# One attention and MoE layer on one core: the logits of the second token quarter moved back, a PSUM bank reassigned, three weight splits moved behind the routing

### What does this kernel compute?

```
xt = x.reshape(T, d)                                    # T = 2048, d = 512
probs = softmax(xt @ Wg)                                # 8 experts
eidx = argmax(probs); gate = probs at eidx
oh = one_hot(eidx, E)
pos = (cumsum(oh, axis=0) * oh).sum(-1) - 1
keep = pos < C                                          # C = 256
xd = zeros(E * C, d).at[eidx * C + pos].set(xt, mode='drop')
h = silu(xd @ W1) * (xd @ W3)                           # H = 704
oe = h @ W2
out = oe at the slot, times gate and keep
shared = silu(xt @ sw1) * (xt @ sw3) @ sw2
return out + shared
```

### Which lines change?

Token tile 15 is turned into bank 4 in place of bank 7, and that turn waits for the 13th read of `x1_bank` by VectorE (token tile 12, also in bank 4) in place of the 12th. `logits(1)` stands behind the last of the projections and `turn_x1(11)`, where it stood behind the projection of tile 12; the wait for its copy ahead of `turn_x1(12, NT)` is gone. On ScalarE the copy of these logits moves behind `root(3)`. On both ScalarE and VectorE the three splits of `FIRST[0]`, which are `conv(13, 3)`, `conv(2, 0)` and `conv(2, 1)`, stood behind step 0 and ahead of the routing, and now stand behind the routing and ahead of step 1.

```
     def x1_bank(t):
 
-        return bank[(2, 3, 5, 6, 7)[t % 5] if t < NT // 2 else (2, 5, 2, 5, 4, 5, 3, 7)[t - NT // 2]]
+        return bank[(2, 3, 5, 6, 7)[t % 5] if t < NT // 2 else (2, 5, 2, 5, 4, 5, 3, 4)[t - NT // 2]]
...
                 elif t >= NT // 2:
-                    pe.wait_ge(sem("x1_lo"), (6, 8, 9, 10, 10, 12, 12, 12)[t - NT // 2])
+                    pe.wait_ge(sem("x1_lo"), (6, 8, 9, 10, 10, 12, 12, 13)[t - NT // 2])
                 turn(x1_bank(t), rows(t)).then_inc(sem("x1_t"), 1)
...
             project(t)
-            if t == 12:
-                logits(1)
             turn_x1(t - 4, t - 3)
+        logits(1)
         pe.wait_ge(sem("y_done"), NT - 2)
         up(0, 0, 0, 512, tokens(0))
         logits(2)
-        pe.wait_ge(sem("lg_ev"), 2)
         turn_x1(12, NT)
...
         root(2, 8, 12)
         take_logits(0)
         conv(13, 0, 0, None)
-        take_logits(1)
         x1_hi(8, 12)
         root(3, 12, NT)
+        take_logits(1)
         conv(13, 1, 0, None)
         conv(13, 2, 0, None)
         take_logits(2)
         x1_hi(12, NT)
         step(0, 0, 512)
         take_logits(3)
-        for kind, cc in FIRST[0]:
-            conv(kind, cc, 0, None)
         ac.wait_ge(sem("rt_d"), 1)
         ACTV(r3["ex"][:], r3["d"][:], ACT.Exp).then_inc(sem("rt_ex"), 1)
         ac.wait_ge(sem("xd_zero"), 16 * (len(ZERO_HALVES) + 1))
         for c in range(FC):
             if c:
                 step(c, 0, 512)
-            for kind, cc in FIRST.get(c, ()) if c else ():
+            for kind, cc in FIRST.get(c, ()):
                 conv(kind, cc, 0, None)
...
         conv(13, 2, 0)
         x1_rest(12, NT)
         step(0, 0, 512)
-        for kind, cc in FIRST[0]:
-            conv(kind, cc, 0)
...
         for c in range(FC):
             if c:
                 step(c, 0, 512)
-            for kind, cc in FIRST.get(c, ()) if c else ():
+            for kind, cc in FIRST.get(c, ()):
                 conv(kind, cc, 0)
         add_shared(0, 0)
```

### What does the profiler show before the change?

How to read it: one execution, slowest core, us unless ns; L and a number is a source line. 1 busy time by engine, 2 the same in 40 slices (tenths; PEclk the granted TensorE clock), 3 DMA queues, 4 the chain that set the end, 5 groups by cost and what they waited for, 6 DMA issues and landing times.

```text
span 1056.1 us, 16114 instructions
## 1 busy us (share of the span) xinstructions
PE 1028.7 (97%) x5570; PEld 721.7 (68%) x5570; DVE 725.8 (69%) x1207; ACT 553.1 (52%) x986; POOL 529.7 (50%) x293
## 2 busy tenths in 40 slices
PE   6999999999999999999999999999999999999996
PEld 5877556465564655545545568788899999998884
DVE  4549877878788888887888568723666666664164
ACT  3311565656666665665665663512465666663126
POOL 2200688988888988889988863140000000004500
PEclk9999999999999999999999999999999999999999
DMA  8944431444316253241353456362377777765604
GB/s 272 320 123 153 114 98 51 117 95 120 101 51 159 53 139 81 65 116 36 88 177 110 140 160 199 90 214 60 111 213 224 213 224 222 235 202 113 100 1 159
DMA packets 159606, 145.76 MB, mean 138 GB/s; under 512 B 39906, under 2 KB 123106, under 8 KB 159281
## 3 DMA queue, kind: packets, MB, share of 16 engines
q1 hardware_dynamic: 152656, 128.64, 43.9%
q0 software_dynamic: 6144, 15.94, 5.5%
q10 hardware_dynamic: 736, 0.30, 0.1%
HBM read 84.71 MB, written 35.68 MB: 114 GB/s over the span
## 4 chain that ended last, share of the span: by engine, by line
PE 89%; DVE 5%; ACT 2%; DMA 2%; issue 1%; SPq 0%; ACTq 0%; DVEq 0%
PE bank L835 19%; PE bank L993 13%; PE bank L1006 12%; PE bank L941 12%; PE bank L1143 10%; PE bank L929 8%; PE bank L1051 4%; PE bank L901 3%; PE bank L1018 3%; PE bank L842 2%; DVE mx L1654 1%; DMA raw<-in_L_ffn_W_dram 1%; PE bank L1120 1%; DVE w2lo L1795 1%; PE bank L874 1%
## 5 line engine op out<-in xcount | busy, mean ns | idle before, releaser
L1383 ACT ACTIVATE prob<-bank 128x512 f32<-128x512 f32 x512 | 289.7, 597 | 188.3 <-PE bank L993 179.9
L1654 DVE TENSOR_REDUCE mx<-bank 128x1 f32<-128x512 f32 x512 | 324.9, 679 | 75.6 <-PE bank L941 72.5
L769 POOL TENSOR_TENSOR psum<-psum,prob 128x1024 f32<-128x1024 f32 x156 | 366.8, 2388 | 0.0
L993 PE MATMUL bank<-Qs,Ks 97*128 97x512 f32 x512 | 208.7, 424 | 0.9 <-DMA Qs<-mrow 0.9
L941 PE MATMUL bank<-Ks,Qs 96*128 96x512 f32 x512 | 184.5, 405 | 3.1 <-DVE mx L1654 1.3
L993 PEld LDWEIGHTS bank<-Qs,Ks 97*128 97x128 f32 x512 | 94.2, 188 | 106.4 <-ACT prob L1383 74.3
L814 POOL DMA_DIRECT2D oe_d<-oe_sb x16 | 8.7, 546 | 250.2 <-ACT oe_sb L1521 249.2
L1006 PE MATMUL bank<-prob,V 128*32 128x512 f32 x1024 | 131.4, 602 | 0.0
L941 PEld LDWEIGHTS bank<-Ks,Qs 96*128 96x128 f32 x512 | 97.0, 189 | 48.9 <-DVE mx L1654 21.8
L769 POOL TENSOR_TENSOR psum<-prob,prob 128x1024 f32<-128x1024 f32 x32 | 76.1, 2396 | 62.7 <-ACT prob L1383 33.9
L929 PE MATMUL bank<-xThi,Wsl 128*128 128x512 f32 x256 | 98.4, 396 | 0.8 <-DVE plane_klo L1644 0.8
(11 more groups left out here) (258 smaller groups left out, 2065.4 us busy)
## 6 DMA issues: line engine op xcount, KB each, us to landing
raw<-in_L_ffn_W_dram SPq DMA_DIRECT2D x120, 256.0 KB, 3.5
Ks<-plane_khi SPq DMA_DIRECT2D x64, 128.0 KB, 2.6
Qs<-plane_qhi SPq DMA_DIRECT2D x64, 128.0 KB, 2.3
raw<-in_L_ffn_sw_dram SPq DMA_DIRECT2D x30, 256.0 KB, 3.6
xdi<-xd_d SPq DMA_DIRECT2D x16, 257.0 KB, 4.3
xin<-in_L_attn_x_dram SPq DMA_DIRECT2D x16, 256.0 KB, 5.1
v_d<-v_sb POOLq DMA_DIRECT2D x16, 256.0 KB, 3.8
Ks<-plane_klo SPq DMA_DIRECT2D x32, 128.0 KB, 2.6
```

What stands on the lines that cost most here:

```text
L769: po.tensor_tensor(psum[:, pr], (prob[0] if kc == 1 else psum)[:, pr], prob[kc % RING][:, pr], ALU.add).then_inc(sem("sum_done"), 1)
L993: nc.tensor.matmul(score_at(v, i), Ks[v.b][0:97, hh, kc * P:(kc + 1) * P], Qs[v.b][0:97, hh, v.hf * HALF:(v.hf + 1) * HALF], start=True, s ...
L1383: ACTV(prob[kc % RING][:, hh, :], score_at(v, i), ACT.Exp, scale=SCALE).then_inc(sem("exp_done"), 1)
L1654: ins = RED(mx[(hf + ahead) % 2][:, 4 * hh + qt, part:part + 1], src, AX.X, ALU.max)
```

### What were the times without the change?

| | before |
|---|---|
| time, median of 3 runs | 1058.66 us (1057.73 to 1060.13) |
| profiled execution: time, span | 1057.73 us, 1056.1 us |
| PE busy | 1028.7 us, 97% |
| PEld busy | 721.7 us, 68% |
| DVE busy | 725.8 us, 69% |
| ACT busy | 553.1 us, 52% |
| POOL busy | 529.7 us, 50% |
| chain that ended last | PE 89%, DVE 5%, ACT 2%, DMA 2%, issue 1% |
| granted TensorE clock, mean | 0.998 |

### What was predicted before the run?

TensorE's own queue was taken to bound the stretch, VectorE only the routing. Logits and bank (1.9 to 2.0 us later), routing gain (0.1) and splits (2.35) gave +4.3 behind the `down` products: 1062.8 us, range 1060.6 to 1064.2.

### Faster or slower?

The edit cost 0.66% of the run time.

The changed kernel takes 1065.86 us (median of 4 runs, 1063.95 to 1066.36) against 1058.86 for the kernel before (median of 4, 1057.73 to 1060.13): ratio 1.0066, 95% interval 1.0048 to 1.0085. It is slower by 7.0 us, as forecast in direction, but above the forecast range.

A forecast was written before the change was run, and what follows sets the result against it.

The forecast's parts named there:

- the logits filled a wait: TensorE ahead of `turn_x1(8)`: moving logits(1), 1.86 us, gains only 0.4; first FFN projection comes 1.5 us later.
- the bank: Tile 15's turn into bank 4 waits for VectorE's read of tile 12: costs 0.5 us; logit transposes 1.9 to 2.0 later.
- the routing gains nothing from moving the splits: VectorE ahead of the routing: it waited for the logit transposes until 673.3 anyhow, so moving the splits gains 0.1 us.
- the sum of the terms: End of the two `down` products: about 690.1 us where it was 685.75, so +4.3; a few later waits may absorb tenths.
- the `down` products behind the wait at their old price: First `down` waits for the second split, at 684.3; the two products, at 3.06 each or little less, end about 690.1.

### Why was the prediction right in direction and too low?

**The main cause.** The kernel is 7.0 us slower (1065.86 against 1058.86 us; 6.4 in a second measurement), and the largest part is the three weight splits, which now stand on VectorE between the routing and the first `down` product of the shared network. TensorE stands for 3.2 us ahead of that product: 1.3 us until VectorE is through with the routing, and 1.9 for two of the splits behind it. In the kernel before, the product started while the routing still ran, 1.3 us ahead of its last step. Filling the wait with 12 useless matmuls, 2.95 us of TensorE work, brought the splits-only kernel from 1062.91 to 1061.34 us and the whole change from 1065.05 to 1063.24, on another chip; against the kernel before on the same chip the rise went from 4.3 to 2.3 us and from 6.4 to 4.2. The other part of the change, the later logits and the reused bank, costs 2.5 us (1061.16 alone, against 1058.62; 2.3 in its trace).

**Right: the logits filled a wait.** The prediction said that TensorE would gain only 0.4 of the 1.86 us that the logits of the second quarter took, because `turn_x1(8)` then waits for the normalised rows, and that the first FFN projection would come 1.5 us later. It came 1.50 to 1.78 later in the two profiles of the whole change; the turn itself began 0.23 to 0.52 earlier.

**Slightly small: the bank.** It gave 0.5 us to the wait of tile 15's turn for VectorE's read of tile 12 in the same bank. The trace shows TensorE standing 0.66 us there and the next projection a further 0.77 later. Ahead of VectorE's read stand ScalarE's copy of the logits and its high part (0.59 and 0.49 us), and 0.14 us pass between the end of the read and the transposes. The logit transposes so came 2.3 us later and not 1.9 to 2.0 (2.2 to 2.6 over the four profiles with this part of the change).

**Right: the routing gains nothing from moving the splits.** The prediction gave it 0.1 us and named the reason: VectorE was free of the splits at 673.42 us (671.07 plus 2.35), and the logit transposes, which it needs, ended at 673.3. With only the splits moved, the transposes lie at the same point to 0.01 us, VectorE waits for them, and the routing's last step starts within 0.02 us of where it did.

**Small: the sum of the terms.** It forecast the shared network 4.3 us later at `up(3)`, the first projection behind the two `down` products. With the clock at full the whole change measured 4.78 (first profile) and 4.68 (wait filled), and the two parts alone 2.33 and 2.50, so they add up. The missing 0.4 is the 0.3 above and 0.1 in what lies between `sidx` and `down(0)` (1.13, 0.63 and 0.14, together 1.90, where 1.8 was taken).

**Wrong: the `down` products behind the wait at their old price.** This is the step that put the time outside the range. The prediction took about 2.9 us for each of the two products wherever they start. Its own numbers held the wait: TensorE would have ended its last projection at about 681.2 (679.17 in the kernel before, plus 2.0) and started `down(0)` at 684.3, three microseconds later. It asked what the wait costs and not what it does to the clock. The three profiles with this wait unfilled show 0, 3.4 and 6.8 us at half clock at this place, and products of 5.70, 7.34 and 8.47 us; the two with it filled show none, and 5.69 and 5.70. With the wait filled the whole change took 1063.24 us, inside the forecast range of 1060.6 to 1064.2. The Trainium skill, "TensorE: Matmul & The Clock Gate", section "HAM oscillation — how this bites in real kernels", describes a loop whose bursts of matmuls are each followed by a wait, so that the next burst starts at the lower clock. The traces agree that a wait can do this, with 1.6 and 2.8 us lost behind one wait of 3.2; but it happened in only two of three profiles, and in one of them 1.3 us after the matmuls had begun again. Section "What's actually happening" of the same page of the Trainium skill says that one kernel runs a different number of matmuls at the lower clock in different runs, by where its start falls. That is said of a kernel's start; the traces show the like in the middle of one, in the 0, 3.4 and 6.8 us above, and the executions of the splits-only kernel range from 1059.30 us at a mean clock of 0.998 to 1065.02 at 0.991.

**Not a part of the change.** In the first profile of the whole change, 1.5 us of the 7.2 by which the spans differ come from a half-clock stretch near 115 us, in code that the change leaves alone, and it appeared in no other profile. Another 0.9 arose behind the moved code: at 894 us the chain goes through a DMA transfer of weights of 6.31 us. It is of the size by which the unchanged kernel differed from itself there (0.6).

**What stays open.** The intervals of the filled and the unfilled kernels overlap (1.0017 with 1.0006 to 1.0029, and 1.0034 with 1.0022 to 1.0046; 1.0040 with 1.0027 to 1.0054, and 1.0060 with 1.0047 to 1.0073). Filled and unfilled kernels ran on different chips, and the unfilled ones were not repeated on the second. Both pairs move by the same 2 us, and the profiles show why, but in how many of the timed executions the clock fell behind this wait was not recorded; the mean clock of an execution also holds the last 5 to 8 us behind the last matmul, which cost nothing. For the splits alone the times follow the mean clock; for the whole change they do not: the three executions at 0.996 took 1064.94 to 1066.67 us, where with the wait filled those at 0.996 and 0.997 took 1062.39 to 1064.26. So the fall of the clock is shown best for the splits alone, and a part of the 2 us of the whole change is not explained.

### What carries over to other kernels?

When a wait of some microseconds (here 3.2) is opened on an otherwise full TensorE, count it twice: the time until the data is there, and the matmuls behind it at half clock in part of the executions; then look at the granted clock in 2 us stretches behind every wait. Before moving work behind a serial chain on another engine, check what that chain waited for: here the 2.35 us of splits lay in time in which VectorE had nothing else to do, and moving them freed at most 0.1 us. Work that seems to delay an engine's queue may be filling a wait, as the logits did: moving 1.86 us of them gained 0.4 us in front and cost 1.5 behind.

### What did the runs show of the hardware?

TensorE's granted clock fell to half around a single wait of 3.2 us, after some 670 us at full clock, and not in every execution: the fall came 2.2 us into the wait in one profile (half clock for 6.8 us), 1.3 us after the work had begun again in another (3.4 us), and not at all in a third. One more fall, of 3.4 us near 115 us, came in one profile of eight behind waits of about 0.9 and 0.2 us that all eight had. Useless matmuls in the wait, 2.95 us of them, made both kernels faster by 1.6 to 1.8 us in their medians (2.0 and 2.2 against the kernel before on the same chip).
